# Large attentions: in three of nine key chunks VectorE adds the negated maximum, its row spread to all partitions by two DMA transfers

## The diff under test

In chunks 2, 4 and 6 of each group the fourth product is gone. SyncE issues two transfers per group, one per head, each of which copies one row of `MR` (512 numbers, 2 KB) into all 128 partitions of a new buffer `MB` (256 KB per transfer). VectorE then adds `MB` to the chunk of scores in place, in the same banks (`subtract`, 128 x 1024 numbers), and the exponential of that chunk waits for VectorE instead of TensorE. `MB` exists once; its next transfers wait until the three additions of the group before are done. The calls of `subtract` stand in VectorE's program after the first maxima of each step.

```diff
--- before.py
+++ after.py
@@ -1052,6 +1053,13 @@
             MAX_AT = [((3,), (4,), ()), ((), (5,), ()), ((6,), (7,), ()), ((), (8,), ()), ((9,), (10,), (11,)),
                       ((12,), (13,), ()), ((14,), (15,), ()), ((16,), (17,), ()), ((18,), (19,), (20,))]
             AHEAD = 3
+
+            SUBS = (2, 4, 6)
+
+            def subs_to(s):
+
+                return len(SUBS) * (s // KC) + sum(c <= s % KC for c in SUBS)
+
             V_FIRST = [0, 3]
             V_TILES = [(0, 1), (2, 3), (TT,), (4, 5), (6, 7)]
             CHUNKS = [(c * P, min((c + 1) * P, KEYSP)) for c in range(KC)]
@@ -1071,6 +1079,7 @@
                 QL = [sb(f"q_lo{k}_{n}", [P, N], F32R) for n in range(2)]
                 V = [sb(f"v{k}_{m}", [P, KC, 2 * P]) for m in range(min(2, groups))]
                 MR = [sb(f"max_rows{k}_{h}", [P, HALF], F32R) for h in range(2)]
+                MB = sb(f"max_spread{k}", [P, 2, HALF])
                 NMX = [sb(f"neg_max_parts{k}_{h}", [P, 3, 2, QT]) for h in range(2)]
                 NMS = sb(f"neg_max_spread{k}", [P, QT, P])
                 PR = [sb(f"p{k}_{i}", [P, 2, HALF]) for i in range(R)]
@@ -1104,6 +1113,8 @@
             nm_min = signal(st + "_max")
             nm_ps, mr = signal(st + "_max_transposed"), signal(st + "_max_rows")
             s_ps, ex = signal(st + "_scores"), signal(st + "_exp")
+            mb = signal(st + "_max_spread")
+            subbed = signal(st + "_max_subtracted")
             pv_ps, o_sb = signal(st + "_pv"), signal(st + "_out_copied")
             add_p = signal(st + "_sum")
             sum_ps, inv = signal(st + "_sums"), signal(st + "_inv_sums")
@@ -1130,6 +1141,15 @@
             def _(sp, b):
                 load_qk(sp, 0)
                 load_v(sp, 0)
+
+            def spread_max(sp, g):
+
+                sp.wait_ge(mr, g + 1)
+                if g:
+                    sp.wait_ge(subbed, len(SUBS) * g)
+                for hd in range(2):
+                    sp.dma_start(MB[:, hd, :], MR[g % 2][hd * DH:hd * DH + 1, :].bitcast(F32).unsqueeze(1).broadcast_to([1, P, HALF])
+                                 ).then_inc(mb, 16)
 
             @part(sp_parts, st)
             def _(sp, b):
@@ -1146,6 +1166,7 @@
                     sp.wait_ge(vw_lo, n_v)
                     load_v(sp, 1)
                 for n in range(pairs):
+                    spread_max(sp, 2 * n)
                     if n:
                         sp.wait_ge(o_wlo, n)
                     sp.dma_start(oraw[:], A[weights[n_q][0]][n * P:(n + 1) * P, :]).then_inc(o_in, 16)
@@ -1155,6 +1176,7 @@
                     if n + 2 < pairs:
                         sp.wait_ge(w_lo, n_kq * (n + 2))
                         load_qk(sp, n + 2)
+                    spread_max(sp, 2 * n + 1)
 
 
             def split_qk(pool, n):
@@ -1352,14 +1374,16 @@
                     pe.wait_ge(ex, s - 1)
                 if c == 0:
                     pe.wait_ge(kq_lo, 5 * n + 4 + h)
-                for lhs, rhs, at in ((KH[q], QH[q], cols), (KH[q], QL[q], cols), (KL[q], QH[q], cols),
-                                     (None, MR[h], slice(0, HALF))):
+                products = [(KH[q], QH[q], cols), (KH[q], QL[q], cols), (KL[q], QH[q], cols)]
+                if c not in SUBS:
+                    products.append((None, MR[h], slice(0, HALF)))
+                for p_, (lhs, rhs, at) in enumerate(products):
                     if lhs is None and c == 0:
                         pe.wait_ge(mr, g + 1)
                     for hd in range(2):
                         ins = pe.matmul(SP_[s % 2][0:z - a, hd * HALF:(hd + 1) * HALF],
                                         ones_r[ROWS[hd], 0:z - a] if lhs is None else lhs[ROWS[hd], a:z],
-                                        rhs[ROWS[hd], at], start=rhs is QH[q] and lhs is KH[q], stop=lhs is None)
+                                        rhs[ROWS[hd], at], start=p_ == 0, stop=p_ == len(products) - 1)
                 ins.then_inc(s_ps, 1)
 
             def values(pe, s):
@@ -1654,7 +1678,10 @@
             def exp(act, s):
                 c = s % KC
                 kk = CHUNKS[c][1] - CHUNKS[c][0]
-                act.wait_ge(s_ps, s + 1)
+                if c in SUBS:
+                    act.wait_ge(subbed, subs_to(s))
+                else:
+                    act.wait_ge(s_ps, s + 1)
                 if s >= R:
 
                     act.wait_ge(pv_ps, s - R + 1)
@@ -1777,6 +1804,16 @@
                     if m < MG * halves:
                         max_part(dve, m // MG, m % MG)
 
+            def subtract(dve, s):
+                g, c = s // KC, s % KC
+                if c not in SUBS:
+                    return
+                kk = CHUNKS[c][1] - CHUNKS[c][0]
+                dve.wait_ge(s_ps, s + 1)
+                dve.wait_ge(mb, 32 * (g + 1))
+                dve.tensor_tensor(SP_[s % 2][0:kk, :], SP_[s % 2][0:kk, :], MB[0:kk].rearrange("p h q -> p (h q)"),
+                                  ALU.add).then_inc(subbed, 1)
+
             @part(dve_parts, st)
             def _(dve, b):
                 k_lo(dve, 0, 0, BANKS[0], 0)
@@ -1795,10 +1832,12 @@
                 for i in range(AHEAD):
                     max_part(dve, 1, i)
                 for n in range(pairs):
-                    g = 2 * n
+                    g, s = 2 * n, 18 * n
                     build = n + 1 < pairs
 
                     max_parts(dve, n, 0, 0)
+                    subtract(dve, s + 0)
+                    subtract(dve, s + 1)
                     max_parts(dve, n, 0, 1)
                     if n:
                         add_out(dve, g - 2, 1)
...
@@ -1819,10 +1862,14 @@
...
+                    subtract(dve, s + 6)
+                    subtract(dve, s + 7)
                     max_parts(dve, n, 3, 1)
                     max_all(dve, g + 1)
 
                     max_parts(dve, n, 4, 0)
+                    subtract(dve, s + 8)
+                    subtract(dve, s + 9)
                     max_parts(dve, n, 4, 1)
...
@@ -1831,18 +1878,26 @@
                         add_out(dve, g - 1, 1)
 
                     max_parts(dve, n, 5, 0)
+                    subtract(dve, s + 10)
+                    subtract(dve, s + 11)
                     max_parts(dve, n, 5, 1)
...
                     max_parts(dve, n, 7, 0)
                     invert(dve, g, 1)
+                    subtract(dve, s + 14)
+                    subtract(dve, s + 15)
                     max_parts(dve, n, 7, 1)
...
```

More of the change, by code:

```diff
@@ L1807, in _ @@
                         k_lo(dve, n + 1, 1, PV)
+                    subtract(dve, s + 2)
+                    subtract(dve, s + 3)
                     max_parts(dve, n, 1, 1)
@@ L1813, in _ @@
                     max_parts(dve, n, 2, 0)
+                    subtract(dve, s + 4)
+                    subtract(dve, s + 5)
                     max_parts(dve, n, 2, 1)
@@ L1833, in _ @@
                     max_parts(dve, n, 5, 0)
+                    subtract(dve, s + 10)
+                    subtract(dve, s + 11)
                     max_parts(dve, n, 5, 1)
                     max_parts(dve, n, 6, 0)
+                    subtract(dve, s + 12)
+                    subtract(dve, s + 13)
                     max_parts(dve, n, 6, 1)
@@ L1845, in _ @@
                     max_parts(dve, n, 8, 0)
+                    subtract(dve, s + 16)
+                    subtract(dve, s + 17)
                     max_parts(dve, n, 8, 1)
```

## The computation

```python
def _L2_xattn_ref(x, latents, mask, g_x, b_x, g_l, b_l, Wq, Wkv, Wout, g_o, b_o):
    ...
    q = jnp.einsum('bnd,de->bne', ln, Wq)
    kv_in = jnp.concatenate([xn, ln], axis=1)
    kv = jnp.einsum('bnd,de->bne', kv_in, Wkv)
    k, v = jnp.split(kv, 2, axis=-1)
    ...
    q = q * scale
    sim = jnp.einsum('bhid,bhjd->bhij', q, k)
    full_mask = jnp.concatenate([mask, jnp.ones((b, m), dtype=bool)], axis=1)
    max_neg = -jnp.finfo(sim.dtype).max
    sim = jnp.where(full_mask[:, None, None, :], sim, max_neg)
    attn = jax.nn.softmax(sim, axis=-1)
    out = jnp.einsum('bhij,bhjd->bhid', attn, v)
    out = out.transpose(0, 2, 1, 3).reshape(b, m, INNER)
    out = jnp.einsum('bne,ed->bnd', out, Wout)
```

## Baseline

| what | value |
| --- | --- |
| time, median of three (lowest to highest) | 3106.89 us (3106.32 to 3107.22) |
| the profiled execution, its time and its span | 3108.29 us, 3106.5 us |
| busy: PE, VectorE, ScalarE, GpSimd | 2421.0, 1815.1, 1056.8, 1536.8 us |
| the chain that ended last: PE, VectorE, ScalarE | 69%, 20%, 5% of the span |
| 2560 to 2810 us: PE, VectorE, ScalarE, GpSimd busy | 240.88, 133.97, 103.60, 195.42 of 250.00 us |
| 2560 to 2810 us: granted clock, share of the span's time that DMA was busy | 0.99, 0.02 |
| DMA moved in all | 64.88 MB in 101270 packets |

### Its profile

The page is one execution under the profiler, slowest core; times in us unless marked ns, Lnnn a source line. Parts: engine busy times, 40 slices in busy tenths (PEclk is TensorE's granted clock), DMA queues, the critical chain, the costliest instruction groups (busy, mean ns, idle before and its releaser), DMA issues.

```text
span 3106.5 us, 38732 instructions
## 1 busy us (share of the span) xinstructions
PE 2421.0 (78%) x14610; PEld 1710.8 (55%) x14610; DVE 1815.1 (58%) x2932; ACT 1056.8 (34%) x1642; POOL 1536.8 (49%) x912
## 2 busy tenths in 40 slices
PE   1674899697899999457747659987968999994575
PEld 1662555486555555257547435546855555553564
DVE  5477555556555555556655674546565555547566
ACT  1122344122344444333512224431223444443334
POOL 2432678321487887315034136872226788781340
PEclk9687999799899999779857789997989999996788
DMA  3000000210000000001020010002100000000020
GB/s 98 22 1 26 13 2 3 82 30 18 21 3 13 9 5 3 11 11 40 12 84 2 1 31 8 4 1 82 41 15 13 9 11 6 3 3 11 11 51 29
DMA packets 101270, 64.88 MB, mean 21 GB/s; under 512 B 21113, under 2 KB 100320, under 8 KB 100832
## 3 DMA queue, kind: packets, MB, share of 16 engines
q1 hardware_dynamic: 101088, 62.47, 7.1%
HBM read 60.36 MB, written 2.10 MB: 20 GB/s over the span
## 4 chain that ended last, share of the span: by engine, by line
PE 69%; DVE 20%; ACT 5%; issue 3%; POOL 1%; DMA 1%; SPq 1%; PEldq 0%; ACTq 0%; DVEq 0%; POOLq 0%
PE PA L1375 13%; PE PA L1360 7%; PE PB L1360 7%; PE PTV L1325 4%; PE PA L228 4%; PE PTV L228 4%; PE PTV L229 4%; PE PTV L230 4%; PE PA L229 4%; PE PA L230 4%; PE PB L228 3%; DVE neg_max_parts L1743 2%; PE PB L230 2%; PE PB L229 2%; DVE stats L292 2%
## 5 line engine op out<-in xcount | busy, mean ns | idle before, releaser
L1201 POOL TENSOR_TENSOR p_sum<-p_sum,p 128x1024 f32<-128x1024 f32 x280 | 665.7, 2378 | 147.3 <-ACT p L1665 130.7
L1743 DVE TENSOR_REDUCE neg_max_parts<-PTV 128x2 f32<-128x1024 f32 x368 | 451.2, 1226 | 418.3 <-PE PTV L1325 418.2
L1375 PE MATMUL PA<-p,v 128*64 128x512 f32 (+1 forms) x1728 | 422.0, 603 | 6.3 <-ACT o_raw L1646 6.3
L1665 ACT ACTIVATE p<-PA 128x1024 f32<-128x1024 f32 x192 | 197.0, 1026 | 478.4 <-PE PA L1360 478.4
L377 PE MATMUL PA<-ident,XN 128*128 128x128 f32 x168 | 39.2, 422 | 245.6 <-DVE XN L322 245.6
L1375 PEld LDWEIGHTS PA<-p,v 128*64 128x64 f32 (+1 forms) x1728 | 107.2, 136 | 180.3 <-issue 131.8
L1325 PE MATMUL PTV<-k_hi,q_hi 64*128 64x512 f32 x736 | 172.1, 461 | 33.8 <-DVE neg_max_parts L1743 33.6
L1665 ACT ACTIVATE p<-PB 128x1024 f32<-128x1024 f32 x192 | 196.2, 1022 | 1.9 <-PE PB L1360 1.9
L377 PEld LDWEIGHTS PA<-ident,XN 128*128 128x128 f32 x168 | 33.9, 225 | 248.6 <-issue 209.8
L1761 DVE RECIPROCAL inv_sums<-PB 128x256 f32<-128x256 f32 x88 | 150.6, 1734 | 29.3 <-PE PB L1382 29.3
L1325 PEld LDWEIGHTS PTV<-k_hi,q_hi 64*128 64x128 f32 x736 | 71.2, 188 | 151.0 <-issue 95.1
(11 more groups left out here) (565 smaller groups left out, 7298.3 us busy)
## 6 DMA issues: line engine op xcount, KB each, us to landing
experts_raw<-in_L_ffn_w_dram SPq DMA_DIRECT2D x48, 256.0 KB, 4.2
experts_raw<-in_L_ffn_w_dram SPq DMA_DIRECT2D x12, 512.0 KB, 6.1
X<-in_x_dram SPq DMA_DIRECT2D x3, 1024.0 KB, 8.5
qk_raw<-in_L_xattn_Wq_dram SPq DMA_DIRECT2D x24, 128.0 KB, 2.2
prep_raw<-in_L_xattn_Wk_dram SPq DMA_DIRECT2D x16, 128.0 KB, 2.3
prep_raw<-in_L_xattn_Wv_dram SPq DMA_DIRECT2D x16, 128.0 KB, 2.3
prep_raw<-in_L_xattn_WqT_dram SPq DMA_DIRECT2D x16, 128.0 KB, 2.3
prep_raw<-in_L_xattn_Wo_dram SPq DMA_DIRECT2D x16, 128.0 KB, 2.3
```

What stands on the lines that cost most here:

```text
L1201: pool.tensor_tensor(PS[g % 2][:], first, PR[s % R][:], ALU.add).then_inc(add_p, 1)
L1375: ins = pe.matmul(OB[ROWS[hd], :], V[n // 2 % 2][0:kk, c, (n % 2) * P + hd * DH:(n % 2) * P + (hd + 1) * DH], PR[s % R][0:kk, hd, :], star ...
L1665: act.activation(PR[s % R][:], src, ACT.Exp).then_inc(ex, 1)
L1743: dve.tensor_reduce(NMX[g % 2][:, i % 2, :, i // 2], both, AX.X, ALU.max, negate=True).then_inc(m_red, 1)
```

## Timing with the edit

Change in run time: +16.6%.

The changed kernel takes 3623.24 us (median of four runs, 3616.13 to 3625.32) against 3107.05 us before. The ratio is 1.1657, with a 95% interval of 1.1637 to 1.1677: 516 us slower.

A forecast was written before the change was run, and what follows sets the result against it. TensorE was taken to set the pace in the large attentions, with the spread of the maximum deciding: 367 us of waits less 33 us for removed matmuls, +334 us, somewhat less for slack, gave 3420 us; range 3085 to 3600 us.

The forecast's parts named there:

- The main cause: Large attentions: the spread of the maximum decides; its two transfers land after the first addition could start, so TensorE waits.
- The landing, said to be 20 us: The two spreads of a group, 512 KB, each out of one partition, one after the other: 16 to 22 us, taken as 20.
- 9.5 us as an estimate: From the skill page's 27.6 GB/s: 9.5 us for one 256 KB spread, 19 us for both.
- the sum of what a late landing costs: TensorE waits 9.8 and 5.5 us in a pair's two groups, 15.3 us for each of 24 pairs, 367 us; less 33, +334.
- slack of other engines: Somewhat less than +334 us where other engines' slack is used up first; stated time 3420 us.
- 20 - 8.7 and 20 - 13 us: Landing of 20 us less the window to the first addition: 8.7 us in a pair's second group, 13 us in the first.
- 1.5 us of each of the 48 waits: TensorE feels a late addition only after some 1.5 us more, taken off the wait in each group.
- 33 us for the removed matmuls: Fourth product, two of a chunk's eight matmuls, 0.23 us; over 144 chunks its removal takes 33 us from the chain.
- has the time: VectorE, busy 133.97 of 250.00 us, can take 144 additions of about 1.2 us; most delay to the exponentials is hidden.
- The other side: Spreads go side by side and land within 8.7 us, half of 33 us kept, about 3092 us; faster by over 0.2%: 0.33.

## Afterwards

### Why the prediction had the direction right and the size too small

**The main cause was foreseen.** The change is slower because the two transfers that spread the maximum land too late. Each reads 256 KB, the same 2 KB for 128 times, out of one partition. Both have landed 19.0 us after the rows are ready, while in the pair of groups that the prediction read, the kernel before leaves 8.7 us in one group and about 13 us in the other. VectorE stands idle for 474.1 us on them, in 48 waits, and DMA becomes 25% of the chain that ended last. With each transfer cut to one row of 2 KB, and every addition kept, the kernel took 3105.7 us; with 256 KB per transfer read from 128 partitions in place of one it took 3104.87 us, and a transfer landed in 2.4 us. So the 516 us hang on the late landing: additions in time, with the removed matmuls to set against them, and 512 KB for each group from many partitions left the time where it was. Whether the single partition or the repeated row makes the transfer slow was not separated.

**The landing, said to be 20 us, was 19.0 us.** It was scaled from the broadcasts of 128 KB in the trace before (3.9 to 5.6 us), times four. With the transfer of one head alone it landed in 11.1 us, and a transfer of one row in 1.7 us, which leaves 9.4 us for 256 KB, or 28 GB/s. By the Trainium skill (SBUF — State Buffer, Door 1: The DMA port swizzle) four partitions behind one port gave 27.6 GB/s, from which the prediction took 9.5 us as an estimate; the trace agrees. The Trainium skill (SBUF — State Buffer, "Can I just issue two DMAs to hit both halves?") also says that two concurrent transfers, one on a tile at partition 0 and one on a tile at partition 64, serialize. The trace nearly agrees: 11.1 us for one and 19.0 us for both, where full overlap would leave 11.1.

**The step that failed is the sum of what a late landing costs.** The prediction's terms come to +334 us, which is 3441 us; it stated 3420 us, 21 us less, for slack of other engines that no row priced. Measured were +516 us (3623.24 us), just above the top of the range, 3600 us. Against its terms 182 us are missing, and one of them, the clock, it had put at nothing:

- It had no term for the clock. For the same 14316 matmuls TensorE was busy for 2493.9 us in the changed kernel and for 2400.0 us with one row per transfer, 94 us less. After its waits of 6.06 and 10.53 us in one pair of groups TensorE goes on at a granted clock of 0.51 and 0.50 (1.2 GHz), and full speed is back only some microseconds later: 0.51 from 3021 to 3024 us, 0.68 to 3030 us, then 1.00. Over the whole execution the granted clock was 0.832 against 0.880. No run held the clock fixed.
- It took 20 - 8.7 and 20 - 13 us as the waits of VectorE, 18.3 us for each of 24 pairs, 439 us. Measured were 474.1 us, 35 more. Of these, 29 us are in the last pair of a large attention, which comes four times (two layers, two batches): its two groups waited 12.2 and 13.4 us on average, those of the other pairs 7.3 and 11.3 us. One pair had been read and taken for all. That the other pairs waited nearly the predicted 7 and 11.3 us is in part luck: the landing was put 1 us too long, and the time until the first addition about as much.
- It let TensorE absorb 1.5 us of each of the 48 waits, 72 us. From one row per transfer to the full spreads TensorE's idle time grew by 427 us (from 699.7 to 1126.9 us, span less busy), so 47 of the 474.1 us were absorbed, 1.0 us of each wait. In the pair from 3000 to 3070 us TensorE stood idle for 10.53 us where VectorE waited 10.82 us, and for 6.06 us where it waited 7.01 us: VectorE's next reduction of maxima stands right behind the late addition in its order, and TensorE needs it.
- It subtracted 33 us for the removed matmuls. With one row per transfer, where every addition is in time, nothing of this is kept. The matmuls alone, left out with no addition, gave 29 us (3078.35 against 3107.26 us); the addition alone, on top of all four products, cost 26 us (3133.68 us). The prediction had written that VectorE "has the time". Its busy share did allow for that; the addition still delays what stands behind it in its order.

These are 94 + 35 + 25 + 33 = 187 us, where 182 are missing. The profiled execution of the kernel with one row per transfer took 3101.49 us, 4 us less than its median, which accounts for most of the difference.

**The other side, priced at 3092 us, does not exist in this form.** It kept half of the 33 us if every spread were in time. With the spreads in time, by one row per transfer or by 128 source partitions, the kernel took 3105.7 and 3104.87 us, no faster than the kernel before, which was measured again with them at 3106.22 us.

**Moving the use later helps as the lateness says.** With the additions in chunks 5, 6 and 7 in place of 2, 4 and 6 the full spreads stayed and the kernel took 3211.15 us. VectorE's waits for them fell from 474.1 to 76.2 us. It was still 105 us slower than the kernel before; 26 us of that show as longer matmuls.

### What to carry to other kernels

A transfer is not priced by its bytes alone: ask how many partitions it reads from. The same 256 KB took 2.4 us out of 128 partitions and 11.1 us as one row of one partition read 128 times, and a second one had to queue behind the first; compare that with the window between the producer and the first use before anything else. Read that window in every kind of iteration, the last one too: here it was about 5 us shorter in the first group of the last pair than in the others.

When work is moved from a busy engine to one with idle time, look at what stands behind the new instruction in that engine's order, not at its busy share: here 144 additions on an engine that was busy for 58% of the span cost 26 us, nearly the 29 us that 288 removed matmuls gave.

A wait of TensorE can cost more than itself. Here 427 us more of idle time, in waits such as those of 6 and 10.5 us after which it went on at a granted clock of 0.50, came with matmuls that took 94 us longer. With the transfer of one head alone, where VectorE's waits were 3.0 to 5.8 us, they took 41 us longer (2440.7 us) for 82 us more of idle time.

### What the runs showed of the hardware that was not expected

A DMA issue can itself be held up. In the timeline of SyncE after the change (start us, us), the load issued behind the two spreads took 6.77 us to issue and the one after it 9.04 us; in the kernel before such an issue took 0.34 to 0.47 us. The first kind of load landed in 18.5 us instead of 2.0, the second in 7.3 instead of 2.2. No wait shows a cost of it: GpSimd waited for the loads of keys and queries for 60.6 us in four waits, against 60.7 us in four before.

```profile
3001.84 1.11 SPq L1151 DMA_DIRECT2D max_spread<-max_rows  x2
3003.00 6.77 SPq L1172 DMA_DIRECT2D wo_raw<-in_L_xattn_Wout_dram  x1
3009.82 9.04 SPq L1131 DMA_DIRECT2D qk_raw<-in_L_xattn_Wq_dram  x1
```

The landing of the first kind, from the DMA issues after:

```profile
wo_raw<-in_L_xattn_Wout_dram SPq DMA_DIRECT2D x16, 128.0 KB, 18.5
```

The DMA share of a stretch does not say how much is moved: 0.91 busy at 28 GB/s during the spreads.
